# Two-layer perceiver on one core: keys of the first self-attention packed two heads to 32 rows, void scores as columns of the values product, first loads reordered

**Trace summary.** One profiled execution on the slowest core, in us unless ns is written; L12 is line 12 of the kernel. 1 busy time (PEld: TensorE's weight loads), 2 busy tenths in 40 slices (PEclk: granted clock), 3 DMA queues, 4 the chain that ended last, 5 costly groups with the idle time before them and its releaser, 6 DMA issues.

```text
span 4145.2 us, 95245 instructions
## 1 busy us (share of the span) xinstructions
PE 3731.5 (90%) x35618; PEld 2483.0 (60%) x35618; DVE 2389.2 (58%) x6957; ACT 1742.1 (42%) x4677; POOL 127.5 (3%) x234
## 2 busy tenths in 40 slices
PE   3999999999999999999977887899998899998885
PEld 1565666666666666666645565666666666666663
DVE  0334434334344343443445553788888888888887
ACT  1333434334334333343322223555555555555552
POOL 0000000000000000000000000000000000000000
PEclk9999999999999999999989998999999999999996
DMA  4100000000000000000032101000000000000000
GB/s 105 26 16 11 16 16 10 18 11 15 18 10 16 16 10 18 13 13 18 9 84 47 33 28 42 18 23 18 18 21 18 18 23 18 18 22 18 18 12 7
DMA packets 118262, 92.22 MB, mean 22 GB/s; under 512 B 35984, under 2 KB 117184, under 8 KB 117440
## 3 DMA queue, kind: packets, MB, share of 16 engines
q1 hardware_dynamic: 118208, 91.50, 8.4%
HBM read 70.47 MB, written 12.60 MB: 20 GB/s over the span
## 4 chain that ended last, share of the span: by engine, by line
issue 60%; PE 18%; DVE 14%; ACT 4%; POOL 1%; SPq 1%; DMA 1%; DVEq 0%; POOLq 0%; ACTq 0%
PE banks L1201 8%; PE banks L1193 3%; PE banks L1334 2%; ACT probs L1735 2%; DVE probs L2242 2%; DVE z L2343 2%; DVE low L2338 2%; SPq L562 1%; PE banks L1318 1%; POOL rstd L802 1%; PE banks L1428 1%; PE banks L1265 1%; DVE low_live L2348 1%; DVE low_live L2349 1%; DVE ties L2351 1%
## 5 line engine op out<-in xcount | busy, mean ns | idle before, releaser
L883 PE MATMUL banks<-cT,wkv 128*128 128x512 f32 x1024 | 511.4, 622 | 10.0 <-ACT kT L1541 4.8
L883 PE MATMUL banks<-wkv,cT 128*128 128x512 f32 x1024 | 479.8, 601 | 16.3 <-ACT v L1541 15.0
L1567 ACT ACTIVATE probs<-banks,neg_max 128x256 f32<-128x256 f32 x512 | 237.3, 470 | 402.2 <-DVE neg_max L1965 402.2
L1541 ACT ACTIVATE v<-banks 128x512 f32<-128x512 f32 x256 | 152.9, 597 | 504.4 <-PE banks L883 504.4
L1972 DVE COPY probsT<-banks 128x512 f32<-128x512 f32 x256 | 177.1, 692 | 293.6 <-PE banks L941 293.6
L1735 ACT ACTIVATE probs<-probs,neg_max 128x256 f32<-128x256 f32 x512 | 253.2, 498 | 155.7 <-DVE neg_max L2242 155.0
L883 PEld LDWEIGHTS banks<-cT,wkv 128*128 128x128 f32 x1024 | 174.4, 190 | 229.0 <-issue 195.2
L883 PEld LDWEIGHTS banks<-wkv,cT 128*128 128x128 f32 x1024 | 182.0, 190 | 183.8 <-issue 154.5
L1201 PE MATMUL banks<-ccT,wk 128*128 128x512 f32 x512 | 275.5, 666 | 3.2 <-ACT ccT L1714 3.2
L1965 DVE TENSOR_REDUCE neg_max<-banks 128x2 f32<-128x512 f32 x256 | 174.0, 690 | 151.6 <-PE banks L929 151.5
L941 PEld LDWEIGHTS banks<-ident,probs 128*128 128x128 f32 x1024 | 124.8, 141 | 154.8 <-issue 114.6
(11 more groups left out here) (296 smaller groups left out, 6947.3 us busy)
## 6 DMA issues: line engine op xcount, KB each, us to landing
c_in<-in_ctx SPq DMA_DIRECT2D x32, 512.0 KB, 3.9
cc_in<-in_ctx SPq DMA_DIRECT2D x32, 512.0 KB, 3.8
f<-in_L_ffn_f SPq DMA_DIRECT2D x8, 1024.0 KB, 10.6
x_in<-in_x SPq DMA_DIRECT2D x32, 128.0 KB, 2.0
v<-v SPq DMA_DIRECT2D x64, 64.0 KB, 2.0
x_after_a<-x_out SPq DMA_DIRECT2D x32, 128.0 KB, 1.7
xb_in<-x_after_a SPq DMA_DIRECT2D x32, 128.0 KB, 2.0
xnbT<-x_after_a SPq DMA_DIRECT2D x32, 128.0 KB, 2.1
```

The lines of the kernel that those rows point to most:

```text
L883: last = pe.matmul(bank[:, cols], lhs(h), rhs(h), start=h == 0, stop=h == DH - 1)
L1541: act.activation(dst, src, ACT.Copy, **how).then_inc(fill_moved.sem, 1)
L1567: last = act.activation(probs[:, i % 2, hh, :], s_ps[:, i % 2, hh, :], ACT.Exp, bias=neg_max[:, n:n + 1], accum_out=row_sum[:, n:n + 1])
```

**Old kernel.**

| what | value |
| --- | --- |
| time, median of 3 runs | 4142.75 us (4140.56 to 4144.46) |
| profiled execution | 4147.04 us, span 4145.2 us |
| mean granted TensorE clock | 0.956 of full speed |
| busy share: TensorE matmul, VectorE, ScalarE | 90%, 58%, 42% |
| stretch 1000 to 1064 us (stage A): TensorE matmul, VectorE, ScalarE busy | 62.90, 25.72, 25.34 us of 64, clock 1.00 |
| stretch 0 to 62 us: TensorE busy, DMA rate | 1.24 us, 108 GB/s |
| stretch 42 to 60 us: DMA rate | 0 GB/s |
| stage A's first context transpose, and first scores of round 0 | at 62.00 us, at 110.95 us |
| same step of two successive rounds (transposes of e) | 1001.05 and 1064.71 us: 63.66 us |
| start of stage C's loads | 2534.79 us |
| landing of a context load after its issue, median | 3.9 us (A), 3.8 us (C) |

**Computes.**

```python
def _L0_attn_ref(x, w_qkv, w_out, b_out, void_q, void_k, void_v, attention_trace, temperature_factor):
    b, n, dim = x.shape            # heads h = 16, width of a head d = 16
    q, k, v = split(x @ w_qkv)
    q, k, v = (to_heads(q), to_heads(k), to_heads(v))
    k = jnp.concatenate([k, jnp.broadcast_to(void_k, (b, h, 1, d))], axis=2)
    v = jnp.concatenate([v, jnp.broadcast_to(void_v, (b, h, 1, d))], axis=2)
    dots = jnp.einsum('bhid,bhjd->bhij', q, k) * dim ** (-0.5)
    dots = dots.at[:, :, n, n].add(10.0)
    temperature = jnp.maximum(1.0 + jnp.abs(attention_trace) * temperature_factor, 1.0)
    attn = jax.nn.softmax(dots / temperature, axis=-1)
    out = jnp.einsum('bhij,bhjd->bhid', attn, v)[:, :, :n, :]
    return out @ w_out + b_out
```

**Modification.** The weights of two heads now stand in one group of 32 rows for the keys (`wk1`), so that keys take two products of 128 columns in place of four. The queries keep four, and each has its head's 16 rows filled and the other 16 zero, at places that alternate with t. The void scores no longer come from the scaled queries: `wv1_void` (the queries' weights times the void key, with the scale) is computed once at the start, gives 16 more columns in the values product, and ScalarE copies them from PSUM to `void1`, which VectorE reads in place of PSUM. At the start, the loads are reordered: the constants of the relative bias first, then the context, the half of `w_kv` that makes keys, and the rest. `round_a(-1)` starts once the keys' half is there and waits for four more loads after its keys; the setup of stage A, longer than before, comes behind it. In stage C the setup on VectorE moves behind `round_c(-2)`.

```diff
@@ -190,11 +190,18 @@
         bo0 = A("bo0", [D])
         gate0 = A("gate0", [1])
         tanh_gate0 = A("tanh_gate0", [1])
-        wqk_pad = A("wqk_pad", [DH, 2, T, J, HS])
+        wq_pad = A("wq_pad", [DH, T, J, HS])
+        wk1 = A("wk1", [DH, T // 2, J, 2, HD])
         wv1 = A("wv1", [DH, D])
         wo1 = A("wo1", [DH, D])
         bo1 = A("bo1", [D])
-        void_k = A("void_k", [T, J, T])
+        wv1_void = A("wv1_void", [DH, H])
+        void_k = A("void_k", [T // 2, 2, J, HD])
+        void_w = A("void_w", [T // 2, J, HD])
+        void1 = A("void1", [H])
+        trace_row = A("trace_row", [H])
+        tfac_row = A("tfac_row", [H])
+        qscale_row = A("qscale_row", [H])
         void_v = A("void_v", [D])
         trace = A("trace", [T])
         tfac = A("tfac", [T])
@@ -230,7 +237,7 @@
         x_mid = A("x_mid", [D])
         x_out = A("x_out", [D])
         q1T = A("q1T", [T, P])
-        k1T = A("k1T", [T, P])
+        k1T = A("k1T", [T // 2, P])
         v1 = A("v1", [BPR, D])
         m1 = A("m1", [H])
         e1 = A("e1", [H * SQ + H])
@@ -571,29 +578,34 @@
                   .then_inc(a_ctx_loaded.sem, 16)
                 sp.dma_start(x_in[:, :], x_rows[bass.ts(r, P), :]).then_inc(a_x_loaded.sem, 16)
 
+            load(rel_bias_sb, L1x["rel_bias"])
+            load(bucket_sb, consts["bucket_of_distance"])
             load(ident[:, :], consts["ident"])
             load_tokens(0)
             halves = lambda w: w.rearrange("(h p) n -> p h n", p=P)
-            load_a(wkv0[:, :, :], halves(L0x["w_kv"]))
-            load_a(wq0[:, :, :], halves(L0x["w_q"]))
-            load_a(g0[:, :], L0x["ln_gamma"].partition_broadcast(P))
-            load_a(b0[:, :], L0x["ln_beta"].partition_broadcast(P))
+            load(wkv0[:, :, 0:INNER], halves(L0x["w_kv"])[:, :, 0:INNER], a_keys_loaded)
+            load(g0[:, :], L0x["ln_gamma"].partition_broadcast(P), a_front_loaded)
+            load(b0[:, :], L0x["ln_beta"].partition_broadcast(P), a_front_loaded)
+            load(wkv0[:, :, INNER:2 * INNER], halves(L0x["w_kv"])[:, :, INNER:2 * INNER], a_front_loaded)
+            load(wq0[:, :, :], halves(L0x["w_q"]), a_front_loaded)
             load_a(bo0[:, :], L0x["b_out"].partition_broadcast(P))
             load_a(gate0[:, :], L0x["gate"].partition_broadcast(P))
             load_a(wo0[:, :, :], halves(L0x["w_out"]))
             sp.wait_ge(a_pads_zeroed, 2)
             for h in range(DH):
-                for qk in range(2):
-                    load_a(wqk_pad[:, h, qk].rearrange("p t j c -> p (t j) c")[:, :, 0:HD],
-                           halves(L0a["w_qkv"])[:, h, qk * D:(qk + 1) * D].rearrange("p (n c) -> p n c", c=HD))
+                for t in range(T):
+                    tile_of = lambda qk: halves(L0a["w_qkv"])[:, h, qk * D + t * J * HD:qk * D + (t + 1) * J * HD].rearrange("p (j c) -> p j c", c=HD)
+                    load_a(wq_pad[:, h, t, :, HD * (t % 2):HD * (t % 2 + 1)], tile_of(0))
+                    load_a(wk1[:, h, t // 2, :, t % 2, :], tile_of(1))
             load_a(wv1[:, :, :], halves(L0a["w_qkv"])[:, :, 2 * D:3 * D])
             load_a(wo1[:, :, :], halves(L0a["w_out"]))
             load_a(bo1[:, :], L0a["b_out"].partition_broadcast(P))
             load_a(void_v[:, :], L0a["void_v"].rearrange("a h b c -> (a h b c)").partition_broadcast(P))
+            load_a(void_k[:, :, :, :, :].rearrange("p u s j c -> p (u s j c)"),
+                   L0a["void_k"].rearrange("a h b c -> (a h b c)").partition_broadcast(P))
+            for dst, src in ((trace_row, L0a["attention_trace"]), (tfac_row, L0a["temperature_factor"])):
+                load_a(dst[:, :], src.rearrange("h a b -> (h a b)").partition_broadcast(P))
             for j in range(J):
-                for t in range(T):
-                    load_a(void_k[HS * j:HS * j + HD, t, j, t:t + 1],
-                           L0a["void_k"][0, J * t + j, 0, :].rearrange("(c a) -> c a", a=1))
                 for dst, src in ((trace, L0a["attention_trace"]), (tfac, L0a["temperature_factor"])):
                     load_a(dst[HS * j:HS * j + HS, :],
                            src.rearrange("(t j) a b -> j (t a b)", j=J)[j].partition_broadcast(HS),
@@ -605,8 +617,6 @@
                 load(dst, src, c_weights_loaded, **how)
 
             rel_dram = nc.dram_tensor("rel_dram", (H, SPAN), F32, kind="Internal").ap()
-            load(rel_bias_sb, L1x["rel_bias"], c_small_loaded)
-            load(bucket_sb, consts["bucket_of_distance"], c_small_loaded)
             for j in range(J):
                 load(head_gate[:, j, :], L1a["head_bias"].rearrange("(t j) -> j t", j=J)[j].partition_broadcast(P),
                      c_small_loaded, allow_slow_non_contiguous=True)
@@ -789,8 +799,7 @@
             for event in events["pool"]:
                 pool.sem_inc(event.sem, event.head)
 
-            pool.memset(wqk_pad[:, :, :, :, :, :], 0.0)
-            pool.memset(void_k[:, :, :, :], 0.0).then_inc(a_pads_zeroed, 1)
+            pool.memset(wq_pad[:, :, :, :, :], 0.0).then_inc(a_pads_zeroed, 1)
             pool.memset(wq2[:, :, :, :, :], 0.0)
             pool.memset(wk2[:, :, :, :, :], 0.0).then_inc(a_pads_zeroed, 1)
             pool.memset(neg_half[:, :], -0.5).then_inc(zeros_set, 1)
@@ -996,12 +1005,14 @@
                 def own_queries_keys():
 
                     pe.wait_ge(own_x_moved.sem, own_x_moved.at(r, 1))
-                    for qk, (bank, made) in enumerate(((q1_ps, q1_made), (k1_ps, k1_made))):
-                        products([(tile(t), lambda h, t=t: wqk_pad[:, h, qk, t].rearrange("p j c -> p (j c)"),
-                                   lambda h: xn1T[:, h, :]) for t in range(T)])(bank).then_inc(made.sem, 1)
+                    products([(tile(t), lambda h, t=t: wq_pad[:, h, t].rearrange("p j c -> p (j c)"),
+                               lambda h: xn1T[:, h, :]) for t in range(T)])(q1_ps).then_inc(q1_made.sem, 1)
+                    products([(tile(u), lambda h, u=u: wk1[:, h, u].rearrange("p j s c -> p (j s c)"),
+                               lambda h: xn1T[:, h, :]) for u in range(T // 2)])(k1_ps).then_inc(k1_made.sem, 1)
 
                 def own_values():
-                    fill(right, products([(slice(0, D), lambda h: xn1T[:, h, :], lambda h: wv1[:, h, :])]), 1 if ahead else 0)
+                    fill(right, products([(slice(0, D), lambda h: xn1T[:, h, :], lambda h: wv1[:, h, :]),
+                                          (slice(D, D + H), lambda h: xn1T[:, h, :], lambda h: wv1_void[:, h, :])]), 1 if ahead else 0)
 
                 def own_scores():
                     pe.wait_ge(q1_moved.sem, q1_moved.at(r, 1))
@@ -1011,10 +1022,8 @@
                             rows = slice(HS * j, HS * (j + 1))
                             for b in range(BPR):
                                 toks = slice(b * SQ, (b + 1) * SQ)
-                                pe.matmul(s1_ps[toks, j, t, :], q1T[rows, t, toks], k1T[rows, t, toks], start=True, stop=True)
-                    for t in range(T):
-                        last = pe.matmul(void_ps, q1T[:, t, :], void_k[:, t].rearrange("p j t -> p (j t)"),
-                                         start=t == 0, stop=t == T - 1)
+                                last = pe.matmul(s1_ps[toks, j, t, :], q1T[rows, t, toks], k1T[rows, t // 2, toks],
+                                                 start=True, stop=True)
                     last.then_inc(s1_made.sem, 1)
 
                 def own_probs():
@@ -1056,6 +1065,8 @@
                 if not attend:
                     context(0)
                 heads()
+                if not attend:
+                    pe.wait_ge(a_front_loaded, 64)
                 steps = ((ahead, lambda: values(0, left, 0)), (attend, lambda: rows(1)), (attend, projection),
                          (ahead, lambda: values(1, right)), (ahead, lambda: values(2, left)), (attend, own_x),
                          (ahead, lambda: values(3, right)), (attend, own_queries_keys), (ahead, lambda: values(4, left)),
@@ -1070,13 +1081,15 @@
                 assert filled[0] == (fill_made.per - 2 * (not context_ahead) if ahead else -1)
 
 
-            pe.wait_ge(c_small_loaded, 16 * (3 + J))
+            pe.wait_ge(consts_loaded, 48)
             pe.matmul(rel_ps, rel_bias_sb, bucket_sb, start=True, stop=True).then_inc(rel_made, 1)
             pe.wait_ge(rel_moved, 1)
 
             pe.wait_ge(consts_loaded, 16)
+            pe.wait_ge(a_keys_loaded, 16)
+            round_a(-1, False, True, True)
             pe.wait_ge(a_weights_loaded, n_a_weights[0])
-            round_a(-1, False, True, True)
+            pe.wait_ge(a_setup, 4)
             with pe.Fori(0, ROUNDS - 2) as r:
                 round_a(r, True, True, True)
             round_a(ROUNDS - 2, True, True, False)
@@ -1512,10 +1525,10 @@
                     keys(1)
 
             pe.wait_ge(c_weights_loaded, n_c_weights[0])
+            round_c(-2, FIRST, ())
```

(96 more changed lines are left out.)

**After the run.** New time over old: 0.9875, so faster.

| kernel | median | lowest to highest | ratio to before, 95% interval |
| --- | --- | --- | --- |
| before | 4141.72 us | 4140.56 to 4144.46 | |
| changed | 4089.0 us | 4084.93 to 4095.54 | 0.9875 [0.9862, 0.9887] |

The changed kernel is 52.7 us (1.25%) faster. The forecast was 4066 us, 76 us less than before.

A forecast was written before the change was run, and what follows sets the result against it. The prediction took stage A to be bound by TensorE, busy 62.90 of 64 us. Rounds 45 + start 28 + stage C 4 = 77 us gave 4066 us, range 4048 to 4088.

The forecast's parts named there:

- The step that failed: Start through round 0: first context near 12 us, bias loads near 58 us, not 86; 28 us gained.
- The mechanism: Round 0: attention outputs wait for values queued after 128 relative bias transfers, 84 us in all; wait grows to some 20 us.
- The shorter round: Stage A rounds: instructions that leave TensorE shorten each round by 1.4 us, about 45 us over 32 rounds.
- both terms: Stage A, TensorE: 8 query and key records go, 0.93 us; void products move behind values, net 0.45 to 0.6 us.
- The new waits in the round: Stage A rounds: ScalarE's extra copy and VectorE's wait end before the 1.23 us scores reduction, so cost nothing.
- The way that would have made the kernel slower: Stage A: chain from scores to transposed probabilities stands bare on TensorE, 32 x 2.8 = 90 us, about 4155 us; slower 0.03.
- Start of stage C: Start of stage C: VectorE's setup hides behind the first projections, so 4 us of TensorE's wait go.

The follow-up runs named there:

- slot 0: Changed kernel with the first instruction of VectorE's round loop set to place 0 in its program by `head_slot`; 4087.29 us, ratio 0.9855.
- slot 192: Changed kernel with the first instruction of VectorE's round loop set to place 192 in its program by `head_slot`; 4089.17 us, ratio 0.9863.
- the six variants: The six follow-up kernels, each the changed kernel with one thing different; 4048.52 to 4120.34 us.
- the run with the late start: Changed kernel, but TensorE and VectorE wait ahead of round -1 for all stage A weights and the small loads; 4088.38 us, ratio 0.987.

**Why the forecast of 4066 us was wrong.**

**Main cause of the measured outcome.** The 52.7 us are for the most part the shorter rounds of the first stage (A), where TensorE is busy for nearly 63 of 64 us: rounds 1 to 31 gave 38.2 us. With keys padded to 32 rows a head again, and nothing else undone, a round took 63.37 us and not 62.47, and the kernel 4120.34 us and not 4089.0. Packing the keys of two heads to 32 rows is thus worth 31 us of the 52.7.

**The step that failed.** The forecast took 28 us for the start, up to the store of round 0, and got 8.7, of which about 1.2 are round 0's share of the shorter round. It held that the 128 loads of the relative bias, which stand in SyncE's transfer queue ahead of round 0's values (the queue carries them from one half of the partitions to the other), would start near 58 us and not at 86. They started at 78.13 us and took 82.43 us. So TensorE, 42.7 us ahead at round 0's scores, waited 38.0 us for those values, where it had waited 5.3. The mechanism was in the forecast; the place of the queue was 20 us off, and the 19 us that the start fell short by are most of the miss of 23 us.

- With these loads issued in four parts behind the stores of rounds 0 to 3, the kernel took 4048.52 us, 40.5 us less, and the wait was gone.
- With TensorE's first context held back from 10.16 to 58.84 us, round 0 ended 2.6 us later. The early start is worth no more than that while the loads stand where they are; the other 6.1 of the 8.7 us are there without it.
- This wait had a price behind it, too: the granted clock there was 0.63, and round 0 ended 12.8 us after the issue that carries its values. With TensorE held back it waited 0.64 us, the clock was 1.00, and this took 9.6 us. The kernel before, with its wait of 5.3 us, already paid most of this (12.1 us at a clock of 0.72), so it adds little to the miss, but holding TensorE back wins these 3 us.

**Why the queue was late.** The forecast gave no working for 58 us, and named only the small loads ahead of the bias loads. Two things were left out. The first is the weights of the last stage (C, layer 1), which are issued ahead of the bias loads and took the queue from 56.89 to 75.4 us. The second is that the queue was held before that: the head bias went out as four transfers of 2 KB in single 4-byte words, whose issues took 8.77 us; the load of x behind them took 8.98 us, and the core's DMA moved 19 GB/s from 45 to 57 us. With the head bias loaded as one row and ordered on VectorE, these were 0.43 us, 5.59 us and 148 GB/s, the bias loads began at 65.70 us, and the kernel took 4076.76 us, 12.2 us less. The kernel before showed the sign: its last small transfer was issued at 41.47 us, behind the same four transfers, and landed by 60.24, when TensorE's wait for it ended, while 0 GB/s were moved from 42 to 60 us:

```profile
39.35 2.07 SPq L562 DMA_DIRECT2D head_gate<-in_L_attn_head_bias  x4
41.47 2.02 SPq L562 DMA_DIRECT2D avg_inv<-in_L_attn_variance_ema  x1
```

The forecast read that gap as a wait of TensorE only, and not as a state of the queue.

**The shorter round: right in kind, a seventh too large.** The forecast took 1.4 us a round and 45 us in all; rounds became 1.20 us shorter, and rounds 1 to 31 gave 38.2 us. On TensorE both terms came out: queries and keys fell from 3.57 to 2.68 us (0.89; forecast 0.93), and values, void scores and scores from 2.72 to 2.15 us (0.57; forecast 0.45 to 0.6). What was missing is for the most part 0.23 us that came back as longer waits. VectorE's pause from the end of a round to its first maximum grew from 0.42 to 0.65 us, and TensorE's wait for the first probabilities from 0.30 to 0.53. No instruction at that place had changed. With VectorE's loop at slot 0, the pause was 0.42 us again and a round 62.24 us; at slot 192 they were 0.54 and 62.36 us. So the code added ahead of the loop lengthened its turns here. The whole times of these two runs, 4087.29 and 4089.17 us, are not told apart from the 4089.0. What makes the three pauses is open.

**The new waits in the round cost nothing, as forecast.** VectorE now waits for ScalarE's copy of the void scores. In the changed kernel's round from 1026 us on, that copy and the two behind it end at 1033.36 us, and VectorE's reduction of the scores, which comes ahead of the wait, at 1034.60. The way that would have made the kernel slower, this chain standing bare on TensorE, did not occur: from 1000 to 1064 us its waits are the two that it had, for ScalarE's `v` (0.47 us, as before) and for the first probabilities (0.53, before 0.30).

**Start of stage C: right.** Forecast 4 us, measured 4.2: the stage's first transposes began 3.95 us behind their context's load and not 8.16, since VectorE's setup no longer stands ahead of them. All kernels with the new order have this; no run undid it alone. Stage B's 1.4 us, with no change of its code, lie within what it varies by (388.8 to 392.4 us in the six variants).

**What to carry to other kernels.**

The earlier start was worth here what the slowest stream behind it allowed. Before pricing one, follow each in-order queue to the first item that the first round needs, count all that is issued ahead of it, and look for stretches in which the queue issues little and moves nothing: here one reordering of transfers was worth 40 us, and 49 us of earlier TensorE work without it 2.6. On TensorE, which bounds the rounds here, records counted in the trace gave the price of removed matmuls to within 0.1 us a round (1.4 forecast, 1.46 measured); what they did not give is the pause at the loop's turn (0.42 us before, 0.65 with 15 more operations ahead of the loop, 0.42 at slot 0). Read it again after a change ahead of the loop, or try other places of the loop.

**What the hardware showed that was not expected.**

- VectorE's pause at the turn of one and the same loop was 0.42, 0.54 or 0.65 us, by the loop's place in the instruction stream alone, in every turn looked at. Two more waits ahead of the loop, in the run with the late start, changed it from 0.65 to 0.54 us.
- Four transfers of 2 KB, written as single 4-byte words, put the transfer queue back by about 12 us (the loads of the relative bias began at 78.13 us with them and at 65.70 without).
- Behind a TensorE wait of 38.0 us the granted clock was 0.63, and the same rest of a round took 12.8 us; behind one of 5.3 us, 0.72 and 12.1 us; behind one of 0.64 us, 1.00 and 9.6 us.
